# Expert stage of a fused cross-attention and mixture-of-experts kernel: wide units over both batches, and a written-out order on each engine

## The chip, the cores and the metric

One Trainium2 chip, all 8 NeuronCores. Each core works on two of the 16 batches, with the weights repeated on every core, and no core talks to another. The metric is the device time of the slowest core in microseconds (us), the median of several runs. The engines are TensorE (PE; its weight loads are shown as PEld), VectorE (DVE), ScalarE (ACT), GpSimd (POOL) and SyncE (SP), which issues most DMAs.

## The reference, cut to what matters

```
x = x + tanh(g_xattn) * attention_and_ff(layernorm(x), ctx)     # x: (16, 256, 128), ctx: (16, 1601, 128)
x = x + tanh(g_ffn)  * moe(layernorm(x))

def moe(x):                                   # 8 experts, d = 128, h = 512
    probs = softmax(x @ router_w.T)
    topv, topi = top_k(probs, 2);  topv /= topv.sum() + 1e-9
    cw  = sum(one_hot(topi, 8) * topv)        # token x expert
    h   = gelu(einsum('td,edh->teh', x, w1))
    y   = einsum('teh,ehd->ted', h, w2)
    return einsum('te,ted->td', cw, y)
```

All eight experts are computed for every token, and their outputs are weighted with cw, which is zero for all but two of them.

## The kernel before, in words

Products are made with a high and a low part of each operand (hi x hi + hi x lo + lo x hi), so that each product of a block takes three matmuls.

The kernel is one long software pipeline of slots. Slots 0 to 103 (NS = 104) are the attention: 8 rounds (two batches, four groups of heads) of 13 key tiles. Slots 104 to 119 (END = 120) are the experts: slot q of that stage is expert q % 8 of batch q // 8. I write In(q, 0) and In(q, 1) for the two halves of `expert_in` (line 1205: 2 blocks of 128 hidden rows, 6 matmuls with 256 columns each), Out(q) for `expert_out` (line 1225: 12 matmuls with 256 columns), and gelu(q, half) for `gelus` (line 536), which reads each half twice: once into the rounded high part (`hid_hi`, lines 541 and 550) and once in full (`P32`, lines 547 and 555). The low part is the difference: DVE makes that of half 0 (`low_hidden`, line 901) and GpSimd that of half 1 (line 648). The In halves go to a ring of three PSUM banks, the hidden buffers are a ring of two slots (so gelu(q) waits for Out(q - 2), by `y_mm`), and the output of the experts goes to two further banks in pairs, freed by the weighting on DVE (`weighted`, line 921: one multiply of 512 elements for two experts, one add of 512, and a last add of 256 for each batch).

Beside the slots run jobs, each of which takes one of three further PSUM banks: TensorE makes something there (`side`), ScalarE or DVE reads it (`evacuate`). For each batch, those of this study follow one another: otr (transpose the attention output), wo (output projection, 8 matmuls for the last half), str (transpose back, then the residual add at line 877 and the statistics), the normalization of the tokens on DVE (`norm_tokens`, line 762, six parts), zt (transpose the normalized tokens; ScalarE and DVE make z_hi and z_lo, which every In reads), lt and ltr (router logits and their transpose, then exp on ScalarE at line 505, which needs another activation table than gelu), `route` on DVE (line 796, six parts: softmax, top two), cwt (transpose the weights), four picks (broadcast the weights of two experts each), and outt (transpose the result, residual add, store).

The order is static. `plan` gives the slots of the attention their jobs by costs; in the expert stage the slots of jobs are fixed by a list: otr 0, wo 1, str 2, zt 5, lt 6, ltr 7, cwt 10, picks 11 to 12, outt 10 and 17, all of batch 1 but the first outt; the last two picks of batch 0 are at 0 and 1. TensorE's loop (line 1254) issues in slot s In(s + 2, 0), Out(s), In(s + 2, 1) and then the jobs. DVE's loop (line 966) issues in slot s the evacuations of the jobs of s - 1, `weighted` in every second slot, then what `beside` (line 937) lists (splitting expert weights, `norm_tokens`, `route`), then `low_hidden` of the next slot. ScalarE's loop (line 559) issues gelu of the next slot, with the evacuations between its halves. Each engine works strictly in its order, with waits on semaphores.

Of the kernel before, what the change touches and what calls it, by code (L numbers as in the profile page):

```python
# [27 lines left out]
B = 16 // CORES  # L28
# [25 lines left out]
NS = R * KT  # L54
NQ = B * E
END = NS + NQ
YLAG = 3
LAST = END + YLAG
# [27 lines left out]

def _place_jobs():
# [3 lines left out]
    for r in range(R):  # L91
        at(r + 1, 2, "otr", r)
        if r + 2 < R:
            at(r, 6, "q", r + 2)
# [15 lines left out]
    at(8, 0, "pick", 0, 2)  # L110
    at(8, 1, "pick", 0, 3)

    FIXED.pop(NS + 2)
    at(R - 1, 7, "wo", 1, 0)
    for q, job in ((0, ("otr", R - 1)), (1, ("wo", 1, 1)), (2, ("str", 1)), (5, ("zt", 1)), (6, ("lt", 1)),
                   (7, ("ltr", 1)), (10, ("cwt", 1)), (11, ("pick", 1, 0)), (11, ("pick", 1, 1)),
                   (12, ("pick", 1, 2)), (12, ("pick", 1, 3)), (E + YLAG - 1, ("outt", 0)),
                   (NQ + YLAG - 2, ("outt", 1))):
        FIXED.setdefault(NS + q, []).append(job)

# [9 lines left out]
def plan():  # L130
    jobs = [list(FIXED.get(s, [])) for s in range(LAST + 1)]
    vector, tensor = [8] * (LAST + 1), [25] * (LAST + 1)
# [32 lines left out]
def build(nc, x, ctx_in, ln, gates_in, Wq, Wkv, Wo, Wff1, Wff2, router_wT, w1, w2, out):  # L165
    stack = ExitStack()
    with stack:
# [76 lines left out]
        yw, pair_sum = (cnT[:, 2 * N * i:2 * N * (i + 1)].rearrange("p (q n) -> p q n", n=N) for i in range(2))  # L244
# [63 lines left out]
        def expert_output(q):  # L308
            return O[:, q // 2 % 2, q % 2 * N:(q % 2 + 1) * N]
# [39 lines left out]
        with nc.Block() as block:  # L349
# [64 lines left out]
            def _(act):  # L414
# [144 lines left out]
                for s in range(LAST):  # L559
                    for half in range(2):  # L560
                        if s + 1 < NS:
                            exps(s + 1, half)
                        elif s + 1 < END:
                            gelus(s + 1 - NS, half)
                        for job, n in JOBS[s - 1] if s and half == 0 else []:
                            evacuate(job, n)

# [84 lines left out]
            def _(dve):  # L652
# [268 lines left out]
                def weighted(j):  # L921

                    b, k = divmod(j, E // 2)
                    here = AT[("pick", b, k)][1]
                    dve.wait_ge(job_bank(here)[1], here // JRING + 1)
                    dve.wait_ge(y_mm, 2 * j + 2)
                    dst = yw if k else pair_sum
                    dve.tensor_tensor(dst, O[:, j % 2, :].rearrange("p (q n) -> p q n", n=N),
                                      cwB[b][:, 2 * k:2 * k + 2, :], ALU.mult).then_inc(y_used, 1)
                    dve.drain()  # L930
                    if k:
                        dve.tensor_tensor(pair_sum, pair_sum, yw, ALU.add)
                        dve.drain()
                    if k == E // 2 - 1:
                        dve.tensor_tensor(acc[:, b, :], pair_sum[:, 0, :], pair_sum[:, 1, :], ALU.add).then_inc(acc_done, 1)

                def beside(s):
# [12 lines left out]
                    for b in range(B):  # L950
# [3 lines left out]
                        elif b and after_str - 1 <= s < after_str + 1:  # L954
                            for part in range(3 * (s - after_str + 1), 3 * (s - after_str + 2)):
                                norm_tokens(b, part)
                        per = 1 if b == 0 else 3
                        if after_ltr <= s and (s - after_ltr) * per < 6:
                            for part in range((s - after_ltr) * per, (s - after_ltr) * per + per):
                                route(b, part)  # L960
# [5 lines left out]
                for s in range(LAST + 1):  # L966
                    if s + 1 < NS:
                        low_probabilities(s + 1)
                    elif s + 1 == NS:
# [7 lines left out]
                    j, odd = divmod(s - NS - YLAG, 2)  # L977
                    if not odd and 0 <= j < NQ // 2:
# [316 lines left out]
```

## Time and profile before

| | |
|---|---|
| median of 3 runs | 427.93 us (427.14 to 428.5) |
| span of the profiled execution, slowest core (7) | 424.8 us |
| spans of the eight cores | 417.2 to 424.8 us |
| time outside the span (median less span) | 3.1 us |
| TensorE, VectorE, ScalarE, GpSimd busy | 83%, 80%, 70%, 49% of the span |
| chain that ended last | TensorE 47%, VectorE 25%, ScalarE 8%, GpSimd 5% |

The profiled execution's own time isn't shown apart from its span, so the 3.1 us compare the span with the median of the other runs. The expert stage begins on this core at 352 us, with the first In (In(0, 0), issued two slots ahead), and the last matmul of an Out ends at 419.1 us. In a timeline the duration of a matmul is from its start to its result, which overlaps the next one; what a matmul costs in a stream is the distance from start to start.

### The profile page before, as it was taken

What the parts mean: (1) busy time and instruction counts of PE and PEld (TensorE: products, weight loads), DVE (VectorE), ACT (ScalarE), POOL (GpSimd) and SP (SyncE); (2) the same over time, 40 slices, a digit from 0 to 9 for tenths busy, and PEclk for the clock granted to TensorE, in tenths of its full rate; (3) what the DMA queues carried; (4) which work ended last, traced back from release to release, by engine and by line L of the source; (5) the groups of instructions that cost most, each with busy time, mean ns of one, the idle gap of its engine ahead of it and who ended that gap; (6) DMA issues with size and microseconds to landing.
All of it is one profiled execution on the core that took longest, in us unless ns stands there. A gap on an engine that the chain in (4) does not pass through costs nothing.

```text
span 424.8 us, 9648 instructions; the slowest of 8 cores (417.2 to 424.8 us)
## 1 busy us (share of the span) xinstructions
PE 354.7 (83%) x3786; PEld 279.7 (66%) x3786; DVE 337.8 (80%) x690; ACT 298.3 (70%) x574; POOL 207.0 (49%) x167
## 2 busy tenths in 40 slices
PE   0179898778999889899999899899686788979784
PEld 0146466656777567687788688688464567978783
DVE  3897879879979689986995887897978999574844
ACT  1285347667788689789987788889666757636771
POOL 3422245377678445565665556556444543323322
PEclk9998969989999899999999999999989889989998
DMA  7314029210010003000000100100000000000000
GB/s 197 85 35 132 2 31 302 67 26 2 2 26 3 2 2 65 2 4 19 9 2 2 26 3 2 27 2 3 2 2 0 2 3 2 0 2 0 2 14 12
DMA packets 6361, 11.86 MB, mean 28 GB/s; under 512 B 1322, under 2 KB 4140, under 8 KB 6316
## 3 DMA queue, kind: packets, MB, share of 16 engines
q1 hardware_dynamic: 5260, 7.06, 6.8%
q0 software_dynamic: 1056, 4.19, 3.7%
q8 instruction: 30, 0.49, 0.4%
q14 instruction: 15, 0.12, 0.1%
HBM read 8.00 MB, written 0.26 MB: 19 GB/s over the span
## 4 chain that ended last, share of the span: by engine, by line
PE 47%; DVE 25%; ACT 8%; issue 7%; POOL 5%; DVEq 4%; POOLq 2%; DMA 2%; ACTq 0%
PE PS L1172 8%; PE PS L1088 7%; PE PS L1173 6%; DVE cm L857 5%; DVE PL L898 4%; PE PS L1196 4%; POOL PL L637 4%; PE PS L1239 4%; PE PS L1200 3%; PE PS L1198 3%; PE PS L1222 3%; DVE w_lo L843 2%; DVEq L842 2%; DMA ctx_sb<-ctx_dram 2%; ACT P L533 1%
## 5 line engine op out<-in xcount | busy, mean ns | idle before, releaser
L637 POOL TENSOR_TENSOR PL<-P,PH 128x640 f16<-128x640 f32 (+1 forms) x104 | 152.5, 1467 | 121.0 <-ACT P L533 120.6
L857 DVE TENSOR_REDUCE cm<-PS 128x1 f32<-128x400 f32 x224 | 118.3, 565 | 17.2 <-PE PS L1088 15.9
L1196 PE MATMUL PS<-VH,PH 128*128 128x65 f16 (+1 forms) x832 | 91.1, 198 | 16.2 <-DVE PL L898 10.1
L1172 PE MATMUL PS<-QH,K 128*128 128x512 f32 (+1 forms) x208 | 98.7, 474 | 3.9 <-ACT P L533 3.9
L1196 PEld LDWEIGHTS PS<-VH,PH 128*128 128x128 f16 (+1 forms) x832 | 76.0, 99 | 39.2 <-DVE PL L898 15.3
L898 DVE TENSOR_TENSOR PL<-P,PH 128x384 f16<-128x384 f32 (+1 forms) x104 | 78.7, 756 | 19.9 <-ACT P L525 18.6
L1198 PE MATMUL PS<-VL,PH 128*128 128x64 f16 (+1 forms) x832 | 89.9, 195 | 0.0
L1200 PE MATMUL PS<-VH,PL 128*128 128x65 f16 (+1 forms) x832 | 89.6, 195 | 0.0
L1173 PE MATMUL PS<-QL,K 128*128 128x512 f32 (+1 forms) x208 | 85.0, 408 | 0.0
L529 ACT ACTIVATE PH<-PS 128x512 f16<-128x512 f32 (+1 forms) x104 | 63.0, 606 | 26.7 <-PE PS L1173 26.0
L1088 PE MATMUL PS<-K,QH 128*128 128x400 f32 x224 | 72.2, 374 | 10.0 <-DVE cm L857 7.2
L1198 PEld LDWEIGHTS PS<-VL,PH 128*128 128x128 f16 (+1 forms) x832 | 77.8, 100 | 0.0
L1200 PEld LDWEIGHTS PS<-VH,PL 128*128 128x128 f16 (+1 forms) x832 | 77.8, 99 | 0.0
L520 ACT ACTIVATE PH<-PS 128x512 f16<-128x512 f32 (+1 forms) x104 | 63.9, 615 | 14.1 <-PE PS L1173 14.0
L525 ACT ACTIVATE P<-PS 128x512 f32<-128x512 f32 (+1 forms) x104 | 64.8, 623 | 6.7 <-DVE PL L898 4.5
L1088 PEld LDWEIGHTS PS<-K,QH 128*128 128x128 f32 x224 | 43.3, 194 | 31.8 <-DVE cm L857 19.5
L533 ACT ACTIVATE P<-PS 128x512 f32<-128x512 f32 (+1 forms) x104 | 63.0, 606 | 0.0
L1172 PEld LDWEIGHTS PS<-QH,K 128*128 128x128 f32 (+1 forms) x208 | 40.1, 193 | 11.8 <-ACT P L533 6.8
L1173 PEld LDWEIGHTS PS<-QL,K 128*128 128x128 f32 (+1 forms) x208 | 40.4, 194 | 2.4 <-issue 0.7
L648 POOL TENSOR_TENSOR QL<-P,QH 128x512 fp32r<-128x512 f32 x16 | 21.9, 1368 | 40.8 <-ACT P L555 40.8
L1239 PE MATMUL PS<-QH,w_hi 128*128 128x256 f32 x64 | 19.0, 296 | 4.9 <-DVE QL L903 4.2
L541 ACT ACTIVATE QH<-PS 128x512 fp32r<-128x512 f32 x16 | 9.6, 601 | 18.8 <-PE PS L1239 18.8
(179 smaller groups left out, 563.7 us busy)
## 6 DMA issues: line engine op xcount, KB each, us to landing
w_raw<-w_dram POOLq DMA_DIRECT2D x2, 2048.0 KB, 16.5
QH<-QH SPq DMA_DIRECT2D x8, 256.0 KB, 3.0
ctx_sb<-ctx_dram SPq DMA_DIRECT2D x2, 768.0 KB, 6.4
K<-K SPq DMA_DIRECT2D x2, 416.0 KB, 3.9
wq_sb<-Wq_dram SPq DMA_DIRECT2D x1, 512.0 KB, 8.2
w_raw<-Wff_dram SPq DMA_DIRECT2D x1, 512.0 KB, 7.5
wo_sb<-Wo_dram SPq DMA_DIRECT2D x1, 512.0 KB, 9.4
QL<-mxT SPq DMA_DIRECT2D x32, 1.0 KB
```

Source lines behind the costliest of these rows:

```text
L520: nc.scalar.activation(PH[0:kp, s % PRING, 0:CH], half_bank(s, 0)[0:kp, :], ACT.Exp, scale=SCALE).then_inc(exp_done, 1)
L525: nc.scalar.activation(P32[0:kp, s % 2, 0:CH], half_bank(s, 0)[0:kp, :], ACT.Exp, scale=SCALE).then_inc(exp_done, 1)
L533: nc.scalar.activation(P32[0:kp, s % 2, CH:GC], half_bank(s, 1)[0:kp, :], ACT.Exp, scale=SCALE).then_inc(exp_done, 1)
L637: nc.gpsimd.tensor_tensor(PL[0:kp, s % PRING, LOWD:GC], P32[0:kp, s % 2, LOWD:GC], PH[0:kp, s % PRING, LOWD:GC], ALU.subtract).then_inc(lo ...
L857: dve.tensor_reduce(cm[:, m // MC, m % MC:m % MC + 1], bank[:, 0:MCHUNKS[m % MC][1]], AX.X, ALU.max).then_inc(free, 1)
L898: dve.tensor_tensor(PL[0:kp, s % PRING, 0:LOWD], P32[0:kp, s % 2, 0:LOWD], PH[0:kp, s % PRING, 0:LOWD], ALU.subtract).then_inc(lo_dve, 1)
L1088: mm = pe.matmul(bank[:, 0:w], QH[:, col:col + P], K1[r // G][:, c0:c0 + w], start=True, stop=True)
L1172: pe.matmul(bank, K1[b][:, ks], QH[:, c0:c0 + CH], start=True, stop=False)
L1173: pe.matmul(bank, K2[b][:, ks], QL[:, c0:c0 + CH], start=False, stop=True).then_inc(scores_done, 1)
L1196: pe.matmul(O[:, half, o0:o0 + DH + 1], hi, VH[0:kp, b, kt, :], start=(kt == 0 and k == 0), stop=False, skip_group_check=True)
L1198: pe.matmul(O[:, half, o0:o0 + DH], hi, VL[0:kp, b, kt, :], start=False, stop=False, skip_group_check=True)
L1200: mm = pe.matmul(O[:, half, o0:o0 + DH + 1], lo, VH[0:kp, b, kt, :], start=False, stop=(kt == KT - 1), skip_group_check=True)
```

## The change

The 16 slots of the stage get another content, by a list of units (expert, batch or both, first slot, slots):

- slots 0 to 2: experts 0 to 2 of batch 0 alone ("narrow", one slot each, as before);
- slots 3 to 12: experts 3 to 7, two slots each, on both batches at once ("wide": each matmul has 512 columns; In(q, u) is one block with 3 matmuls, Out(q) is two blocks with 6 matmuls, and the two slots of a unit add up in one bank);
- slots 13 to 15: experts 0 to 2 of batch 1 (narrow).

`weighted` works by unit: a multiply of 256 elements for each batch of it, and one add (of 256, or of 512 when both batches have a sum already), straight into `acc`. The loops over the slots end at slot 103 on DVE and TensorE and at 104 on ScalarE, and what follows is written out. `plan`'s costs below slot 104 stay as they are.

```diff
+NARROW = 3
+def _units():
+    out = [(e, 0, e, 1) for e in range(NARROW)]
+    out += [(e, None, NARROW + 2 * (e - NARROW), 2) for e in range(NARROW, E)]
+    return out + [(e, 1, NQ - NARROW + e, 1) for e in range(NARROW)]
+UNITS = _units()
+SLOT = {q0 + i: (n, i) for n, (e, b, q0, width) in enumerate(UNITS) for i in range(width)}
...
+    FIXED[NS] = [("otr", R - 1), ("wo", 1, 1), ("str", 1), ("zt", 1), ("pick", 0, 2), ("pick", 0, 3), ("lt", 1),
+                 ("ltr", 1), ("cwt", 1), ("pick", 1, 1), ("pick", 1, 2), ("pick", 1, 3), ("pick", 1, 0), ("outt", 0),
+                 ("outt", 1)]
...
+        def expert_output(n):
+            return O[:, n % 2, 0:N if UNITS[n][1] is not None else B * N]
...
+                evacuate_late("otr", R - 1)
+                gelus(2, 0)
+                gelus(2, 1)
+                evacuate_late("zt", 1)
+                gelus(3, 0)
+                evacuate_late("pick", 0, 2)
+                gelus(3, 1)
+                evacuate_late("pick", 0, 3)
+                evacuate_late("lt", 1)
+                gelus(4, 0)
+                gelus(4, 1)
+                gelus(5, 0)
+                evacuate_late("ltr", 1)
+                gelus(5, 1)
+                gelus(6, 0)
+                gelus(6, 1)
+                gelus(7, 0)
+                evacuate_late("cwt", 1)
+                gelus(7, 1)
+                for q in range(8, NQ):
+                    gelus(q, 0)
+                    if q < 12:
+                        evacuate_late("pick", 1, (q - 7) % (E // 2))
+                    gelus(q, 1)
...
+                def weighted(n):
+                    e, only, q0, width = UNITS[n]
+                    dve.wait_ge(y_mm, q0 + width)
+                    batches = range(B) if only is None else [only]
+                    for i, b in enumerate(batches):
+                        here = AT[("pick", b, e // 2)][1]
+                        dve.wait_ge(job_bank(here)[1], here // JRING + 1)
+                        fresh = n == (NARROW if b else 0)
+                        ins = dve.tensor_tensor(acc[:, b, :] if fresh else yw[:, b, :],
+                                                expert_output(n)[:, i * N:(i + 1) * N], cwB[b][:, e, :], ALU.mult)
+                    ins.then_inc(y_used, 1)
...
+                low_hidden(1)
+                weighted(0)
+                evacuate_late("wo", 1, 1)
+                low_hidden(2)
+                evacuate_late("str", 1)
+                for part in range(6):
+                    norm_tokens(1, part)
+                weighted(1)
+                evacuate_late("zt", 1)
+                low_hidden(3)
+                weighted(2)
+                for part in range(NS - SPLIT_AT, 2 * E):
+                    split_experts(part)
+                low_hidden(4)
+                evacuate_late("ltr", 1)
+                for q in range(5, 8):
+                    low_hidden(q)
+                    for part in range(2 * q - 10, 2 * q - 8):
+                        route(1, part)
+                weighted(NARROW)
+                for q in range(8, NQ + 2):
+                    if q < NQ:
+                        low_hidden(q)
+                    n, half = SLOT[q - 2]
+                    if n > NARROW and half == UNITS[n][3] - 1:
+                        weighted(n)
+                    if q >= NQ:
+                        evacuate_late("outt", q - NQ)
...
-                    if b == 0 and u == 0:
+                    if n < E and part == 0 and u == 0:
                         pe.wait_ge(w_split, 2 * e + 2)
-                    if e == 0 and u == 0:
-                        here = AT[("zt", b)][1]
+                    if q in (0, NARROW) and u == 0:
+                        here = AT[("zt", q // NARROW)][1]
...
-                    if q >= 4:
-                        pe.wait_ge(y_used, q // 2 - 1)
+                    if n >= 2:
+                        pe.wait_ge(y_used, n - 1)
...
+                expert_in(2, 0)
+                side_late("otr", R - 1)
+                expert_out(0)
+                side_late("wo", 1, 1)
+                expert_in(2, 1)
+                side_late("str", 1)
+                expert_out(1)
+                expert_out(2)
+                side_late("zt", 1)
+                expert_in(3, 0)
+                side_late("pick", 0, 2)
+                expert_in(3, 1)
+                side_late("pick", 0, 3)
+                expert_in(4, 0)
+                side_late("lt", 1)
+                expert_in(4, 1)
+                for q in range(3, NQ):
+                    if q + 2 < NQ:
+                        expert_in(q + 2, 0)
+                    expert_out(q)
+                    if q == 3:
+                        side_late("ltr", 1)
+                    elif q == 5:
+                        side_late("cwt", 1)
+                    elif 6 <= q < 10:
+                        side_late("pick", 1, (q - 5) % (E // 2))
+                    elif q == NQ - 2:
+                        side_late("outt", 0)
+                    if q + 2 < NQ:
+                        expert_in(q + 2, 1)
+                side_late("outt", 1)
```

## Rows read from the trace of the kernel before

**Rows 1.** The page's first line: the spans.
```profile
span 424.8 us, 9648 instructions; the slowest of 8 cores (417.2 to 424.8 us)
```

**Rows 2.** Waits of TensorE, 352 to 425 us: us in total, times, longest.
```profile
PE PS L1239 <- DVE QL L903: 4.2, 2, 3.0
PE PS L1147 <- DVE cwc L833: 3.0, 2, 1.8
PE PS L1127 <- DVE acc L935: 2.2, 1, 2.2
PE PS L1222 <- ACT P L555: 1.5, 1, 1.5
PE PS L1222 <- DVE z_lo L886: 1.0, 1, 1.0
PE PS L1239 <- POOL QL L648: 0.6, 1, 0.6
```

**Rows 3.** Groups by line and form, TensorE, 351.9 to 424.8 us; one of six alike.
```profile
L1239 PE MATMUL PS<-QH,w_hi 128*128 128x256 f32 x64 | 19.0, 296 | 4.9 <-DVE QL L903 4.2 <-POOL QL L648 0.6
```

**Rows 4.** Timeline of TensorE: start, us, form; the last two pairs bound runs of matmuls.
```profile
303.71 0.39 PE L1172 MATMUL PS<-QH,K 128*128 128x512 f32 x1
303.94 0.40 PE L1173 MATMUL PS<-QL,K 128*128 128x512 f32 x1
...
376.97 0.55 PE L1239 MATMUL PS<-QH,w_hi 128*128 128x256 f32 x1 [3.00 <-DVE QL L903]
...
380.30 0.29 PE L1222 MATMUL PS<-z_hi,w_hi 128*128 128x256 f32 x1
...
385.74 0.28 PE L1239 MATMUL PS<-QH,w_hi 128*128 128x256 f32 x1
...
387.04 0.28 PE L1239 MATMUL PS<-QH,w_lo 128*128 128x256 f32 x1
```

**Rows 5.** Timeline of ScalarE, 383 to 393 us.
```profile
383.05 0.60 ACT L541 ACTIVATE QH<-PS 128x512 fp32r<-128x512 f32 x1 [1.02 <-PE PS L1239]
...
384.76 0.63 ACT L555 ACTIVATE P<-PS 128x512 f32<-128x512 f32 x1
...
391.96 1.28 ACT L505 ACT_TABLE_LOAD   x1 [0.28 <-DVE logits L893]
```

**Rows 6.** Stretches: length, busy of PE, PEld, DVE, ACT, POOL; granted clock, DMA share, GB/s.
```profile
376.00:384.00 8.00, 6.91 (x44) 6.70 (x44) 4.82 (x14) 3.01 (x6) 1.32 (x2) 0.79 0.01 2
```

**Rows 7.** Timeline of DVE: the end of the stage and the last route parts.
```profile
399.79 0.17 DVE L791 TENSOR_REDUCE r<-sel 128x2 f32<-128x16 f32 x1
...
400.69 1.16 DVE L823 TENSOR_SCALAR r<-r 128x2 f32<-128x2 f32 x1
...
402.74 0.18 DVE L833 TENSOR_TENSOR cwc<-sel,cwc 128x16 f32<-128x16 f32 x1
...
419.19 0.69 DVE L928 TENSOR_TENSOR cnT<-PS,PH 128x512 f32<-128x512 f32 x1 [0.58 <-PE PS L1239]
...
420.74 0.43 DVE L935 TENSOR_TENSOR acc<-cnT 128x256 f32<-128x256 f32 x1
```

**Rows 8.** Timeline of DVE, 370 to 379 us.
```profile
370.45 0.48 DVE L877 SCALAR_TENSOR_TENSOR x_sb<-PS,gates,x_sb 128x256 f32<-128x256 f32 x1 [1.48 <-PE PS L1127]
...
371.43 0.67 DVE L928 TENSOR_TENSOR cnT<-PS,cwB 128x512 f32<-128x512 f32 x1
372.24 0.80 DVE L320 TENSOR_TENSOR small<-stats 128x2 f32<-128x2 f32 x1
...
374.84 1.22 DVE L346 SCALAR_TENSOR_TENSOR small<-small 128x2 f32<-128x2 f32 x1
376.13 0.69 DVE L903 TENSOR_TENSOR QL<-P,QH 128x512 fp32r<-128x512 f32 x1
...
378.15 0.60 DVE L774 TENSOR_SCALAR zn<-x_sb,small 128x128 f32<-128x128 f32 x2
```

**Rows 9.** Timeline of GpSimd, 374 us.
```profile
374.78 1.26 POOL L648 TENSOR_TENSOR QL<-P,QH 128x512 fp32r<-128x512 f32 x1 [1.76 <-ACT P L555]
```

More of the change, by code:

```diff
@@ L91, in _place_jobs @@
     for r in range(R):
-        at(r + 1, 2, "otr", r)
+        if r + 1 < R:
+            at(r + 1, 2, "otr", r)
         if r + 2 < R:
@@ L109, in _place_jobs @@
     at(7, 12, "pick", 0, 1)
-    at(8, 0, "pick", 0, 2)
-    at(8, 1, "pick", 0, 3)
-    FIXED.pop(NS + 2)
     at(R - 1, 7, "wo", 1, 0)
[L115 to L119, printed above, removed]
+    FIXED[NS] = [("otr", R - 1), ("wo", 1, 1), ("str", 1), ("zt", 1), ("pick", 0, 2), ("pick", 0, 3), ("lt", 1),
+                 ("ltr", 1), ("cwt", 1), ("pick", 1, 1), ("pick", 1, 2), ("pick", 1, 3), ("pick", 1, 0), ("outt", 0),
+                 ("outt", 1)]
 _place_jobs()
@@ L130, in plan @@
 def plan():
-    jobs = [list(FIXED.get(s, [])) for s in range(LAST + 1)]
-    vector, tensor = [8] * (LAST + 1), [25] * (LAST + 1)
+    jobs = [list(FIXED.get(s, [])) for s in range(NS + 1)]
+    vector, tensor = [8] * (NS + 1), [25] * (NS + 1)
     for s in range(NS):
@@ L558, in _ @@
                 exps(0, 1)
-                for s in range(LAST):
+                for s in range(NS + 1):
                     for half in range(2):
@@ L919, in divide @@
                             ALU.mult).then_inc(o_evac, 1)
[L921 to L929, printed above, removed]
-                    dve.drain()
[L931 to L935, printed above, removed]
+                def weighted(n):
[9 more added lines that the diff above has]
+                    ins.then_inc(y_used, 1)
+                    dve.drain()
+                    if n == 0:
+                        return
+                    b0, b1 = (0, 1 if n == NARROW else B) if only is None else (only, only + 1)
+                    ins = dve.tensor_tensor(acc[:, b0:b1, :], acc[:, b0:b1, :], yw[:, b0:b1, :], ALU.add)
+                    if n in (E - 1, len(UNITS) - 1):
+                        ins.then_inc(acc_done, 1)
+                    dve.drain()
                 def beside(s):
@@ L953, in beside @@
                             norm_tokens(b, s - after_str)
[L954 to L960, printed above, removed]
+                        if b == 0 and after_ltr <= s < after_ltr + 6:
+                            route(b, s - after_ltr)
                 group_shift(0, 2)
@@ L965, in _ @@
                 low_probabilities(0)
-                for s in range(LAST + 1):
+                for s in range(NS):
                     if s + 1 < NS:
                         low_probabilities(s + 1)
-                    elif s + 1 == NS:
+                    else:
                         low_hidden(0)
@@ L976, in _, with evacuate_late @@
                         divide(s // KT)
-                    j, odd = divmod(s - NS - YLAG, 2)
-                    if not odd and 0 <= j < NQ // 2:
-                        weighted(j)
                     beside(s)
-                    if NS <= s < END - 1:
-                        low_hidden(s + 1 - NS)
+                def evacuate_late(*job):
+                    evacuate(job, AT[job][1])
+                low_hidden(1)
[26 more added lines that the diff above has]
+                        evacuate_late("outt", q - NQ)
             @block.tensor
@@ L1216, in expert_in @@
                         pe.wait_ge(exp_done, 2 * (2 * (NS + q) + u - SRING + 1))
-                    cols = tokens_of(b)
-                    for k in (2 * u, 2 * u + 1):
-                        bank = half_bank(NS + q, u)[:, k % 2 * N:(k % 2 + 1) * N]
+                    cols = tokens_of(b) if b is not None else slice(0, TOKENS)
+                    for k in (2 * u, 2 * u + 1) if b is not None else (2 * part + u,):
+                        bank = half_bank(NS + q, u)
+                        if b is not None:
+                            bank = bank[:, k % 2 * N:(k % 2 + 1) * N]
                         ws = slice(k * P, (k + 1) * P)
@@ L1245, in ahead @@
                         scores(s, u)
-                    elif s < END:
+                    else:
                         expert_in(s - NS, u)
@@ L1253, in _ @@
                         ahead(s, u)
-                for s in range(LAST):
+                for s in range(NS):
                     jobs = JOBS[s]
```

39 lines of the change are left out of this document (21 added, 18 removed).

## The prediction

> **What bounds the kernel now.** I read the spans of the cores first: 424.8 us on the slowest, 417.2 on the fastest [rows 1]. The median of the runs, 427.93, is 3.1 above the profiled span, so I sum changes against 424.8 and carry the 3.1 over unchanged. Next the waits of TensorE from 352 us on, the expert stage: six waits that I count, 3.0 + 1.5 + 1.2 + 1.2 + 1.0 + 0.6 us, and 2.2 before the last transposes [rows 2] (L1239 has two, 3.0 and so 1.2; of L1147's 3.0 one, 1.8, lies before 352.2 and is not touched, so 1.2 is the later one). The reader is to see that TensorE otherwise streams: the stage is 384 expert matmuls, of which one of six groups stands in [rows 3], and twelve of them, an Out(q), start within 1.30 us and so take 118 ns each [rows 4]. A slot of 24 is 2.83 us. Other engines have slack: after Out(q-1) ends at T, ScalarE runs gelu(q+1) from T + 0.1 to T + 2.3 (L541 at 383.05, L555 ends at 385.39 [rows 5]), while TensorE needs Out(q+1) only at T + 4.3. So time in this stage is TensorE's stream plus its waits plus its slow clock: after the 3.0 us wait, 15 steps take 3.33 us instead of 1.77 (376.97 to 380.30, [rows 4]), 1.5 us lost at the 1.2 GHz level (granted clock 0.79 over those 8 us, [rows 6]). Up to slot 0 of the stage both kernels issue the same work, since the jobs planned below slot 104 stay.
>
> **Term 1, width.** Before: 384 matmuls of 256 columns. After: 144 of 256 and 120 of 512, the same 98,304 columns. In the attention stage a 512-column matmul with the same kind of operand starts 0.23 us before the next [rows 4]; two of 256 are 0.236. That is at most 120 x 0.006 = 0.7 us; with the rounding of 10 ns in the rows I take 0, bounds -1.3 (if the 11 ns by which 118 exceeds 256 columns at 2.4 GHz is a fixed cost of each matmul, 120 of them go) and +0.5. The Trainium skill, "TensorE: Matmul & The Clock Gate", section "Back-to-back issue gap", gives columns / 2.4 GHz plus 2.5 ns for each, by which the term would be -0.3 us; the trace's steps are wider than that.
>
> **Term 2, the weighting.** DVE multiplied and added pairs at 512 elements; now it works in pieces of 256, slightly more of it in all, beside matmuls. What counts is after the last Out: before, multiply, add and final add from 419.19 to 421.17 [rows 7], 1.98 us. After, a multiply and an add of 256, 0.43 each with one gap of 0.08: 0.94. **-1.05 us.** The batch-0 output now leaves just ahead of batch 1's; its DVE step sits ahead of the last weighting but beside Out(15): 0, at worst +0.5 if the two stores collide.
>
> **Term 3, the batch-1 chain (otr, wo, str, normalize, zt).** The wide units read both batches, so In(3) now needs z of batch 1; before, that was In(8). Between str and zt TensorE has only Out(1) and Out(2), 2.83 us. The DVE chain from str's evacuation (370.45) to the end of zn (378.75) took 8.30. Out of it go the weighting (371.43 to 372.24), low_hidden (376.13, 0.6) and two collisions with GpSimd (0.65 in the 0.80 us L320, 1.06 in the 1.22 us L346, which ran while GpSimd's 374.78 operation did) [rows 8, 9]: 5.2 remain. After, one such collision falls into it (GpSimd's low part of slot 2, a 1.26 us operation, comes just then), 1.1, plus 0.3 of low_hidden(2) and handover: 6.6. Wait 3.8, against 3.0 before at Out(4), which disappears: **+0.8** (bounds -0.3 without the collision, +1.8 with two). The following wait for z_lo, 1.0, is the same. The clock falls as it did after the 3.0 us wait: 0.
>
> **Term 4, ltr and the table loads.** ScalarE needs two table loads for the router's exp, of 1.28 us each, with the exp about 2.8 us (the first: [rows 5]). Before it cost TensorE 1.5. Now DVE reaches ltr late, behind weighted(2), the last two weight splits and low_hidden(4): about 1.5 after TensorE has issued it. From ltr TensorE has In(5,1), In(6,0), Out(4), In(6,1), 3.5 us, and then In(7,0) needs the bank that gelu(5,1) frees: 1.5 (DVE late) + 0.3 (its two small steps) + 2.8 (ScalarE) + 1.1 (the two reads of gelu(5,1)), 5.7 us after ltr. Wait 2.2: **+0.7** (0 to +1.5).
>
> **Term 5, cwt, the largest.** TensorE's text is Out(5), cwt, In(7,1). cwt waits for route(1, 5) on DVE. DVE's order is low_hidden(6), route 2 and 3, low_hidden(7), route 4 and 5. low_hidden(7) needs gelu(7,0), and that needs Out(5), since the hidden buffers are a ring of two. So from the end of Out(5) there pass at least 0.1 + 1.1 (gelu pair) + 0.65 (low_hidden) + 2.1 (route 4 and 5, 399.79 to 402.92 less the 1.0 that L823 lost to GpSimd [rows 7]) = 4.0 us in which TensorE has nothing, for everything is queued behind cwt. Before, the same parts ran beside Out(10) and the wait was 1.2. Moreover gelu(5,1) is late by term 4, so low_hidden(6) and route 2 and 3 end about 2.3 after Out(5), with one collision: wait 5.3. **+4.1** (bounds +2.8, +5.2). Wider than the 3.0 that was followed by the slow clock, so the same 1.5 is paid once more: **+1.4** (0 if the clock holds; +2.9 if the wait of term 4 brings it down too; the waits of 1.0 to 1.5 before did not).
>
> **Term 6, later waits.** pick(1,1) gates weighted(3), which frees the bank of Out(7): after Out(6), gelu(8,0), the copy and two multiplies take 2.7 us, TensorE has 2.2: 0.45, in place of the 1.2 before: **-0.7**. The last wait for GpSimd stays near 0.5: **-0.1**.
>
> Sum: 0 - 1.05 + 0.8 + 0.7 + 4.1 + 1.4 - 0.7 - 0.1 = +5.1. Span 429.9, time **433.0 us**.
>
> **Rivals.** (a) *Slower by less*: the cwt wait is its minimum, 4.0, and the clock holds: +5.1 - 1.3 - 1.4 = +2.4, 430.3. For it: other work may be ahead of my walk; against: a 3.0 us wait was enough for the slow level. (b) *Nothing measurable*: as (a), and the width brings its 1.3 and ltr its 0: +0.4, 428.3. It needs three low ends at once. (c) *Faster: the route is hidden.* Place: cwt. If TensorE found cwt's operand as early as before (wait 1.2, no slow clock), the sum is 5.1 - 4.1 - 1.4 = -0.4, and with no collision in term 3, -1.5: 426.4. It decides once the cwt wait is under about 2 us. Against it stands the order itself, in which low_hidden(7) comes ahead of route 4 and 5. (d) *Faster: the wide matmuls are much cheaper.* Were narrow ones bound by their weight loads and not by columns, a wide one would cost as much as one narrow, 0.118: 433.0 - 120 x 0.118 = 418.8. It outweighs the rest from 0.236 - 5.1 / 120 = 0.193 us each downward. The row at 0.23 speaks against it [rows 4]. The same section of that page of the Trainium skill tells of a measured stream of 131 ns for 512 columns; by that the term would be -12.6 us and the time 420.4; the trace disagrees by 0.10 us a matmul. (e) *The change does not do what it says*: the columns could only fail to widen if a unit were issued twice; the diff's loops cover each block once, so I give it nothing.
>
> **Chances.** Forecast, slower by 4 to 7: 0.62; (a) and what lies between, and the upper tail: 0.24; (b) 0.07; (c) 0.05; (d) 0.02. About 0.3%, 1.3 us, is what a measurement of this kernel can tell from no change. Faster 0.07, same 0.07, slower 0.86. Range: low end with the minimum of term 5, the clock held, and the low width bound partly in: 429.5; high end with terms 4 and 5 at their upper bounds and a second slow stretch: 5.1 + 0.8 + 1.1 + 1.5 = 8.5, rounded down to a little, 436.3.
>
> **What would show it.** In the profile after: a PE wait on the L1147 successor (cwt) of 4 to 5.5 us, the longest of the stage, in the middle of the slots, followed by 3 us at 1.2 GHz; a wait of about 3.8 at the zn transposes and 1.0 before In(3); 512-column steps of 0.23 us; about 2 us at In(7,0) released by ScalarE; a tail from the last Out to the end shorter by 1. Wrong if the cwt wait is below 2 us, if 512-column steps are below 0.2, or if a wait that I do not name exceeds 1.5.

## The result and the profile after

The changed kernel takes 436.81 us (median of four runs), the kernel before 427.98 in the same comparison: ratio 1.0196, 95% interval 1.0152 to 1.0241, so slower by 8.4 us with an interval of 6.5 to 10.3. I had forecast 433.0 and a range of 429.5 to 436.3. The direction was right, the size was too small, and the median lies just outside the range. Of the runs one, at 454.37, had four cores of one die at a lower clock; it is left out of the ratio.

In this document "the stage" is the time from the start of the first In to the result of the last Out, and "the tail" what follows to the end of the span. They can be read on every core, and are far steadier than the whole: the attention part ahead of the stage, the same program in all kernels here, takes until 344.5 to 352.0 us on the eight cores before and until 341.8 to 354.1 after.

| | stage, eight cores (median) | tail | slow clock in the stage |
|---|---|---|---|
| before | 66.9 to 67.4 (67.1) | 5.7 | 3.1 to 3.5 us |
| after | 74.1 to 75.2 (74.4) | 5.3 to 5.4 | 8.6 to 9.4 and 2.5 to 2.9 us |

Stage and tail together are 7.0 us longer, of the 8.4 that the runs show. Five cores of the changed kernel enter the stage at the slow clock; the three that do not have stages of 74.1, 74.2 and 74.8. The profile after, on its slowest core, 0:

```profile
span 434.4 us, 9427 instructions; the slowest of 8 cores (421.4 to 434.4 us)
```

The waits of TensorE after, 353 us to the end (columns as in [rows 2]):

```profile
PE PS L1209 <- DVE cwc L868: 6.7, 2, 4.8
PE PS L1193 <- DVE zn L809: 3.2, 1, 3.2
PE PS L1189 <- DVE acc L972: 2.0, 1, 2.0
PE PS L1287 <- ACT P L562: 1.3, 1, 1.3
PE PS L1287 <- issue: 1.0, 1, 1.0
PE PS L1309 <- POOL QL L683: 0.3, 1, 0.3
PE PS L1309 <- DVE acc L965: 0.2, 1, 0.2
```

L1209 is cwt, and its 4.8 is the longest wait of the stage, where [rows 2] has 1.2 (6.7 less 4.8 is the wait of batch 0's cwt, which both kernels have). L1193 is zt (3.2), and the "issue" of 1.0 is the wait for z_lo. In the timeline of TensorE after, the first columns are start and duration:

```profile
354.11 0.36 PE L1287 MATMUL PS<-z_hi,w_hi 128*128 128x256 f32 x1
...
372.00 0.41 PE L1193 MATMUL PS<-ident,zn 128*128 128x128 f32 x2 [3.21 <-DVE zn L809]
373.39 0.77 PE L1287 MATMUL PS<-z_hi,w_hi 128*128 128x512 f32 x1 [0.98 <-issue]
373.96 0.63 PE L1287 MATMUL PS<-z_lo,w_hi 128*128 128x512 f32 x1
374.38 0.63 PE L1287 MATMUL PS<-z_hi,w_lo 128*128 128x512 f32 x1
374.94 0.58 PE L1216 MATMUL PS<-cwT,pick 16*128 16x256 f32 x1
...
382.61 0.54 PE L1309 MATMUL PS<-QH,w_hi 128*128 128x512 f32 x1
382.99 0.39 PE L1309 MATMUL PS<-QL,w_hi 128*128 128x512 f32 x1
383.22 0.40 PE L1309 MATMUL PS<-QH,w_lo 128*128 128x512 f32 x1
...
396.72 0.59 PE L1209 MATMUL PS<-ident,cwc 128*16 128x128 f32 x2 [4.83 <-DVE cwc L868]
...
428.66 0.28 PE L1309 MATMUL PS<-QH,w_lo 128*128 128x256 f32 x1
```

The steps of 512 columns are 0.42 us from 373.96 on and 0.23 at 382.99. So for 9.4 us behind the wait TensorE works without another wait, at half speed. The stretches view says the same (columns as in [rows 6], where the kernel before has 0.79 over 8 us):

```profile
372.00:384.00 12.00, 11.02 (x30) 7.33 (x30) 6.42 (x11) 5.90 (x12) 2.86 (x2) 0.57 0.00 0
396.00:400.00 4.00, 3.28 (x9) 2.64 (x10) 0.77 (x4) 1.46 (x3) 0.22 (x1) 0.57 0.00 0
```

DVE around the cwt wait, and at the end, with one GpSimd row:

```profile
390.44 0.90 DVE L938 TENSOR_TENSOR QL<-P,QH 128x512 fp32r<-128x512 f32 x1 [1.98 <-ACT P L554]
...
393.83 0.69 DVE L938 TENSOR_TENSOR QL<-P,QH 128x512 fp32r<-128x512 f32 x1
...
426.73 1.47 DVE L972 TENSOR_TENSOR acc<-acc,cnT 128x256 f32<-128x256 f32 x1
...
429.44 0.48 DVE L912 SCALAR_TENSOR_TENSOR x_sb<-PS,gates,x_sb 128x256 f32<-128x256 f32 x1 [0.15 <-issue]
429.84 0.41 DVE L965 TENSOR_TENSOR cnT<-PS,PH 128x256 f32<-128x256 f32 x1
```

```profile
426.64 1.28 POOL L683 TENSOR_TENSOR QL<-P,QH 128x512 fp32r<-128x512 f32 x1 [1.79 <-ACT P L562]
```

The row at 390.44 is low_hidden(6): DVE stood idle for 2.0 us before it, with four route parts still to do. The row at 393.83 is low_hidden(7), and it did not wait. At the end the last Out is done at 428.94, and the last weighting starts at 429.84, since an add that ran while GpSimd's operation did (1.47 us instead of 0.42), a weighting and the residual add of batch 0 stand ahead of it.

### The profile page after: what moved, and what is told of

The parts are those of the page before. It is cut to its first block, busy times and chain, and to the rows that moved or that the text cites. A ratio compares the mean times of both kernels' runs of the same rounds, so it can differ in the third digit from the quotient of the medians.

```text
span 434.4 us, 9427 instructions; the slowest of 8 cores (421.4 to 434.4 us)
## 1 busy us (share of the span) xinstructions
PE 360.4 (83%) x3666; PEld 276.6 (64%) x3666; DVE 340.5 (78%) x700; ACT 297.6 (69%) x574; POOL 205.5 (47%) x167
## 4 chain that ended last, share of the span: by engine, by line
PE 48%; DVE 26%; ACT 8%; issue 6%; DVEq 5%; POOL 3%; DMA 2%; POOLq 1%; SPq 0%; ACTq 0%
PE PS L1234 7%; PE PS L1150 7%; PE PS L1235 6%; DVE cm L892 6%; PE PS L1287 5%; DVE PL L933 5%; PE PS L1258 4%; PE PS L1309 3%; PE PS L1262 3%; PE PS L1260 3%; POOL PL L672 3%; DMA wkv_sb<-Wkv_dram 2%; DVE w_lo L878 2%; PE PS L1051 2%; ACT PH L536 1%
## 5 line engine op out<-in xcount | busy, mean ns | idle before, releaser
L672 POOL TENSOR_TENSOR PL<-P,PH 128x640 f16<-128x640 f32 (+1 forms) x104 | 150.9, 1452 | 120.9 <-ACT P L540 120.6
L1150 PE MATMUL PS<-K,QH 128*128 128x400 f32 x224 | 70.8, 373 | 10.7 <-DVE cm L892 9.1
L938 DVE TENSOR_TENSOR QL<-P,QH 128x512 fp32r<-128x512 f32 x16 | 12.2, 762 | 12.8 <-ACT P L554 12.3
L1287 PE MATMUL PS<-z_hi,w_hi 128*128 128x256 f32 (+1 forms) x44 | 18.2, 414 | 2.3 <-ACT P L562 1.3
```

The costliest lines, as they stand in the source:

```text
L672: nc.gpsimd.tensor_tensor(PL[0:kp, s % PRING, LOWD:GC], P32[0:kp, s % 2, LOWD:GC], PH[0:kp, s % PRING, LOWD:GC], ALU.subtract).then_inc(lo ...
L1150: mm = pe.matmul(bank[:, 0:w], QH[:, col:col + P], K1[r // G][:, c0:c0 + w], start=True, stop=True)
```

## The experiments

Each is the changed kernel with one edit unless it says otherwise. Single runs of one kernel varied by several us, so I read mainly the stage on eight cores; each ratio is to the kernel before. The timed differences come out larger than those of stage and tail in most runs, and in three the interval does not hold what stage and tail show: e10 (6.1 us timed, 2.3 in stage and tail), e11 (3.4 and 1.1) and e15 (6.4 and 3.4). What is over lies outside stage and tail, where the program is the same, and no run here shows why.

**Route and cwt.** e2 moves one low_hidden:

```diff
-                for q in range(5, 8):
-                    low_hidden(q)
-                    for part in range(2 * q - 10, 2 * q - 8):
-                        route(1, part)
+                low_hidden(5)
+                route(1, 0)
+                route(1, 1)
+                low_hidden(6)
+                for part in range(2, 6):
+                    route(1, part)
+                low_hidden(7)
```

> DVE does route 2 to 5 in one go after low_hidden(6), and low_hidden(7) after them, so cwt no longer depends on Out(5). Theory A (the prediction's chain Out(5), gelu(7,0), low_hidden(7), route 4 and 5 bounds the cwt wait of 4.8 us): the wait falls to about 2.3 us, and the slow clock after it goes; 3 to 4 us less than the changed kernel. Theory B (DVE is held at low_hidden(6) already, by gelu(6,0), which stands behind the two table loads; Out(5) adds nothing): the wait falls by the 0.6 us of one low_hidden, to 4.2, the slow clock stays, and the time falls by 0.6.

The cwt wait, on core 0:

```profile
PE PS L1212 <- DVE cwc L868: 4.2, 1, 4.2
```

The wait fell by 0.6 us, the stage to 73.6 to 74.5 (median 73.8). Ratio 1.0184 (1.0127 to 1.0240). These are theory B's numbers: the chain through Out(5) that I had made the floor of this wait did not bound it. e3 puts all of route ahead of low_hidden(6):

```diff
-                low_hidden(6)
-                for part in range(2, 6):
+                for part in range(2, 6):
                     route(1, part)
+                low_hidden(6)
                 low_hidden(7)
```

> DVE does all six route parts right after low_hidden(5), then low_hidden(6) and (7). Theory B (DVE held at low_hidden(6)): the route ends 5.3 us after its start instead of 9.4, about 4 us earlier, the cwt wait falls from 4.8 to 0.5 to 1.0 and no slow clock follows it: 4.5 to 5.5 us less than the changed kernel. Rival: low_hidden(6), now 2.5 us later, holds gelu(8,0) and Out(6): a new wait of 1.5 us or more before Out(6) or at pick(1,1), and the gain is 3 or less.

```profile
PE PS L1210 <- DVE cwc L868: 2.5, 1, 2.5
```

Stage 70.3 to 70.7, so 4.0 less, and no core has a slow stretch after cwt. Ratio 1.0078 (1.0018 to 1.0137). The wait itself fell by 2.3 only, not by 4: route took 7.2 us (381.27 to 388.43 on core 0), as two GpSimd operations now fell into it. The rest of the gain goes with the slow stretch. The 4.0 lie between the theory's 4.5 and the rival's 3, and the rival's new wait before Out(6) did not come.

**Width.** e4 issues each wide matmul as two:

```diff
-                    for k in (2 * u, 2 * u + 1) if b is not None else (2 * part + u,):
+                    for k, i in [(2 * u, 0), (2 * u + 1, 1)] if b is not None else [(2 * part + u, 0), (2 * part + u, 1)]:
...
+                        for i in range(1 if b is not None else 2):
+                            at = cols if b is not None else slice(i * N, (i + 1) * N)
```

> The changed kernel with each 512-column matmul issued as two of 256 columns, one for each batch, into the same bank, so that only the width is undone and the order stays. Theory A (width is worth nothing, the columns cost the same): within 0.7 us of the changed kernel, all waits as in it, steps of 0.118 us. Rival B (wide matmuls cost or save): 120 wide ones at a step 10 ns off would show as 1.2 us or more. For the slow stretch after zt: if the width lengthens it, it is 3 to 4 us here; if not, 8.6 to 9.4 as in the changed kernel.

Stage 74.2 to 75.0 (74.3 against 74.4), with the slow stretch at 8.8 to 9.4. Ratio 1.0165 (1.0110 to 1.0220). The width is worth nothing that can be measured, and does not lengthen the slow stretch.

**The tail.** e6 moves the last residual adds behind the last weighting, and weighted(8) ahead of low_hidden(15):

```diff
-                    if q < NQ:
+                    if q < NQ - 1:
                         low_hidden(q)
...
-                    if q >= NQ:
-                        evacuate_late("outt", q - NQ)
+                    if q == NQ - 1:
+                        low_hidden(q)
+                evacuate_late("outt", 0)
+                evacuate_late("outt", 1)
```

> Only the end is changed: on DVE weighted(8) stands before low_hidden(15) and the residual add of batch 0 after the last weighted. Theory (term 2 of the prediction, 1.05 us, was right, but DVE was not free for it, since an add that GpSimd held, weighted(9) and the residual add ran behind the last Out): the last weighted starts 0.1 us after the last Out ends instead of 0.9, and the time from the end of the last Out to the end of the span falls from 5.3 to 5.5 us to 4.5 to 4.8. Rival (the two stores, now issued closer together, collide): it stays above 5.1.

The tail is 4.4 to 4.5, 0.9 less, so the forecast for it held. But low_hidden(15) now came late, Out(15) waited 1.8 us for it instead of 0.3, and the stage grew by 0.9 to 75.3: ratio 1.0190 (1.0128 to 1.0252), nothing gained. A later last Out by itself leaves less of DVE's work behind it, so this run alone doesn't show that term 2 was to be had.

**The slow stretch after zt.** The picks of batch 0 are matmuls with 16 rows, thin beside the Ins. e1 moves them:

```diff
                 expert_in(3, 0)
-                side_late("pick", 0, 2)
                 expert_in(3, 1)
-                side_late("pick", 0, 3)
                 expert_in(4, 0)
                 side_late("lt", 1)
                 expert_in(4, 1)
+                side_late("pick", 0, 2)
+                side_late("pick", 0, 3)
```

> The changed kernel has a stretch at 1.2 GHz of 8.6 to 9.4 us after the wait for zt, in all eight cores, though TensorE streams in it; the kernel before had 3.1 to 3.5 us after a wait of 3.0. In that stretch stand the two picks of batch 0 (matmuls with 16 rows) between the wide Ins. Here they are issued after In(4,1), behind lt; the waits ahead of the stretch stay as they are. Theory A (the thin picks between the Ins keep the clock down): the stretch falls to 3 to 4.5 us and the time by 2 to 3 us against the changed kernel, to a ratio of 1.013 to 1.016 against the kernel before (the changed one had 1.020). Rival B (the length is set by the longer wait ahead of it, 3.2 + 1.0 us, or by the wide matmuls): the stretch stays at 8.5 or more and the ratio at 1.018 to 1.022.

The stretch fell to 5.2 to 6.0 us, between the two theories, and some 1.7 us of the fall are the picks' own time at the slow clock, which no longer lies in it. The stage fell to 72.9 to 73.8 (73.2). But the stretch after cwt, 2.5 to 2.9 us in the changed kernel, grew to 4.2 to 4.6 us, though nothing had changed around it and its wait was still 4.8. Ratio 1.0180 (1.0116 to 1.0243). e7 moves lt behind In(4,1) as well, and e5 puts the picks ahead of zt, into the wait:

```diff
                 expert_out(2)
+                side_late("pick", 0, 2)
+                side_late("pick", 0, 3)
                 side_late("zt", 1)
                 expert_in(3, 0)
-                side_late("pick", 0, 2)
                 expert_in(3, 1)
-                side_late("pick", 0, 3)
```

> As e1, and lt (three matmuls with an 8-column result side) also behind In(4,1): four wide Ins follow one another after the wait for z_lo, with nothing thin between, and the waits ahead stay 3.2 and 1.0. Theory A (thin matmuls between the Ins keep the clock down): the slow stretch falls from 5.2 to 6.0 us in e1 to the 3.1 to 3.5 of the kernel before, and the stage to 72 or less. Rival (a stretch of whole Ins starts as late in any case, as the gap with zt in it was 4.5 us long): it stays at 5 or more, as in e1.

> The stage, from the first In to the end of the last Out, took 74.1 to 75.2 us on the eight cores of the changed kernel, 66.9 to 67.4 on those of the kernel before. Here the two picks of batch 0 stand between Out(2) and zt, so that they fill 0.9 us of the wait for zn. Theory A (the wait decides whether the clock falls; 2.5 us in e3 did not bring it down, 3.0 did): the wait becomes 2.3, no slow stretch follows, the stage becomes 69.5 to 71. Rival (the zt transposes and the 1.0 us after them count as part of the gap): the clock falls all the same, a slow stretch of 3 to 6 us stays, the stage becomes 72 to 73.5.

e7: 5.4 to 5.5 us on seven cores and 2.9 on the eighth, stage 73.0 to 73.7 (the eighth 75.8), ratio 1.0144 (1.0072 to 1.0217). e5: waits of 2.5 and 1.0 us, the clock fell all the same, for 5.2 to 5.7 us; stage 73.3, ratio 1.0161 (1.0090 to 1.0231). Both are the rival's numbers: moving lt brought nothing, and a wait of 2.5 us, harmless at cwt in e3, with one of 1.0 behind it, was enough here.

Then the price. e9 and e10 fill the waits with useless wide matmuls (their results are overwritten by the next In):

```diff
+                def fill(q, u, count):
+                    pe.wait_ge(gelu_done, 2 * (2 * q + u - SRING + 1))
+                    for _ in range(count):
+                        pe.matmul(half_bank(NS + q, u), w1_hi[:, 0, 0:P], w2_hi[:, 0, :], start=True, stop=True)
...
+                fill(3, 0, 13)
                 side_late("zt", 1)
+                fill(3, 0, 4)
...
+                        fill(7, 1, 20)
                         side_late("cwt", 1)
```

> The changed kernel with useless matmuls of 512 columns in the waits: 13 ahead of the zt transposes and 4 behind them, into the bank that In(3,0) overwrites; at 0.233 us each they end as the waits end. Theory C (the slow clock after the zt wait costs about 4 us of the stage): no slow stretch after zt, the stage falls from 74.1 to 75.2 to 69.5 to 71.5, and TensorE then waits longer at In(7,0), for the table loads are what they were. Rival D (the slow clock hides work that ScalarE and DVE need the time for anyway, and what it costs comes back as waits): the stage falls by less than 1.5.

> As e9, and 20 such matmuls ahead of cwt, in its wait of 4.8 us. The slow stretch of 2.5 to 2.9 us after cwt goes. If the whole price of the slow clock is what the prediction missed, the stage is 1.2 to 1.5 below that of e9, about 69: then of the 7.3 us by which the changed kernel's stage is longer than 67.1, some 5.5 are the slow clock and 2 the waits.

e9 (without the last of the three): stage 72.4 to 72.9, no slow stretch after zt, but one of 5.0 to 5.5 us after cwt, and 2.0 instead of 1.3 us of waiting for the table loads. That lies between theory C and rival D. Ratio 1.0165 (1.0111 to 1.0220). e10, on core 0:

```profile
PE PS L1287 <- ACT P L562: 2.0, 1, 2.0
PE PS L1189 <- DVE acc L972: 2.0, 1, 2.0
PE PS L1309 <- DVE QL L938: 0.4, 1, 0.4
PE PS L1209 <- DVE cwc L868: 0.3, 1, 0.3
```

The 4.8 us in front of cwt are now full: the timeline of TensorE has

```profile
381.07 4.71 PE L1344 MATMUL PS<-w_hi 128*128 128x512 f32 x20
386.09 0.38 PE L1209 MATMUL PS<-ident,cwc 128*16 128x128 f32 x2 [0.30 <-DVE cwc L868]
```

so cwt comes no earlier than 5.0 us after Out(5) all the same. Seven cores have no slow stretch behind a wait, and the stage is 69.9 to 70.0 there; on the eighth (71.1) the clock fell after the 2.0 us wait for the table loads. Ratio 1.0142 (1.0098 to 1.0185). So the slow clock costs the changed kernel's stage 4.4 us (74.4 less 70.0; 4.2, 4.2 and 4.9 on its three cores that enter the stage at the fast clock, as all of e10's do). For the kernel before, e12 and e16 fill its wait of 3.0 us ahead of Out(4), and e16 also the one of 1.15 ahead of Out(12):

```diff
+                    if s in (NS + 4, NS + 12):
+                        at, count = (AT[("zt", 1)][1], 12) if s == NS + 4 else (AT[("outt", 1)][1], 4)
+                        spare, free = job_bank(at)
+                        pe.wait_ge(free, at // JRING)
+                        for _ in range(count):
+                            pe.matmul(spare, w1_hi[:, 0, 0:P], w2_hi[:, 0, :], start=True, stop=True)
```

> The kernel before with 12 such matmuls in its wait of 3.0 us ahead of Out(4). The slow stretch of 3.1 to 3.5 us behind it goes: the stage falls from 67.1 by 1.5 us to 65.6, ratio 0.996. If what it costs comes back as a longer wait for zt (1.05 us), the stage stays within 0.5 of 67.1.

> e12 with 4 more useless wide matmuls in the wait of 1.15 us ahead of Out(12), where the clock fell on four of eight cores. Theory (that wait brought it down there): all eight cores stay fast, stage 65.5 to 65.8 on each, against 66.9 to 67.4 in the kernel before, ratio 0.995 to 0.998. Rival (it falls at another wait of 1.2 to 1.5 us instead): some cores keep a slow stretch of 3 us and a stage of 67.

e12: four cores without a slow stretch and with a stage of 65.6 to 65.8; on the other four the clock fell after the 1.15 us wait instead, for 3.4 to 3.6 us, and the stage was 67.1 to 67.7. Ratio 1.0007 (0.9965 to 1.0049). e16: no slow stretch behind a wait on any core, stage 65.6 to 65.7 on six cores and 66.1 on the two that begin the stage slow. On core 0, e16 first, then the kernel before:

```profile
349.00:385.00 36.00, 34.56 (x292) 31.84 (x292) 26.30 (x54) 24.04 (x47) 13.10 (x9) 1.00 0.00 1
```

```profile
344.00:380.00 36.00, 31.96 (x265) 29.94 (x265) 25.69 (x53) 22.19 (x43) 12.02 (x9) 0.93 0.00 1
```

The granted clock is 1.00 over the 36 us in which the kernel before had 0.93. Ratio 0.9946, interval 0.9907 to 0.9986: faster than the kernel before by 2.3 us (0.6 to 4.0), of which stage and tail show 1.7, and so faster than the changed kernel too.

**What makes it long.** Three more runs on the length of the slow stretch. e13 is e1 with two matmuls of 128 rows and 256 columns where each pick had stood; e15 is the kernel before with thin matmuls put into its slow stretch; e14 is the changed kernel with the four fills behind zt alone.

```diff
                 expert_in(3, 0)
+                full(262, 2)
                 expert_in(3, 1)
+                full(262, 2)
                 expert_in(4, 0)
```

```diff
+                        if q == 4 and k in (0, 2):
...
+                            for i in range(2):
+                                pe.matmul(spare[:, i * N:(i + 1) * N], pick[:, i, :], cwT[:, :], start=True, stop=True)
```

> The order of e1 (picks behind In(4,1)), with two useless matmuls of 128 rows and 256 columns in each of the two places where the changed kernel has a pick. Theory A (what counts is that the picks are thin, 16 rows): the slow stretch is as in e1, 5 to 6.5 us. Rival (it is the place of the rise in time, not the kind of work): 8.6 to 9.4, as in the changed kernel, which has the same number of columns there.

> The kernel before with two useless pick matmuls (16 rows) after the first and after the third block of Out(4), inside its slow stretch of 3.1 to 3.5 us. Theory A (thin matmuls in the stretch keep the clock down): it grows by more than the 0.9 to 1.4 us that the four take themselves, to 6 us or more. Rival: 3.1 to 4.5.

> The changed kernel with 4 useless wide matmuls behind the zt transposes alone, so that the wait of 3.2 us stays and that of 1.0 goes (at the slow clock they take 1.7 us, so that In(3,0) comes up to 0.8 later). Theory E (the 1.0 us wait, coming in the slow state, puts the rise off): the slow stretch, counted from the fills, is 3 to 5 us. Rival (only the 3.2 us counts, and what follows from In(3,0) on): the rise comes where it came before, 9 us after the zt transposes or more.

e13: 5.0 us on seven cores and 3.3 on one, stage 73.3 to 73.5, ratio 1.0189 from two runs (1.0034 to 1.0345). e15: 6.7 to 10.1 us, stage 69.7 to 71.4 where the kernel before has 67.1, ratio 1.0150 (1.0101 to 1.0199). The timeline of e15, core 1:

```profile
372.74 0.55 PE L1239 MATMUL PS<-QH,w_hi 128*128 128x256 f32 x1 [3.00 <-DVE QL L903]
...
373.65 0.79 PE L1245 MATMUL PS<-cwT,pick 16*128 16x256 f32 x2
...
382.17 0.41 PE L1239 MATMUL PS<-QL,w_hi 128*128 128x256 f32 x1
...
382.60 0.28 PE L1222 MATMUL PS<-z_hi,w_hi 128*128 128x256 f32 x1
382.72 0.28 PE L1222 MATMUL PS<-z_lo,w_hi 128*128 128x256 f32 x1
```

After the same wait of 3.00 us as in [rows 4], the steps are still long at 382.17, 9.4 us later; in the kernel before they are short after 3.3. Four thin matmuls did that, and their own time is some 1.7 us of it at the slow clock. With full matmuls where the picks had stood in the changed kernel (e13) the long stretch does not come. So it is the kind of matmul and not the place. Whether the few rows do it is not shown apart from the short pauses that come with them: each pair of picks takes 0.4 us more from start to start than two full matmuls of 256 columns do at the slow clock, and the full ones make no such pause. Nor is the length fixed by the matmuls alone: the same program gave 6.7 to 7.1 us on some cores of e15 and 9.8 to 10.1 on others. e14: the clock rose about 3.3 us after the zt transposes, so that only the fills and In(3,0) were slow, although the picks stood where they always had. The stage is 73.2 to 73.6, and the slow stretch after cwt again longer (3.8 to 4.6 us); on four cores it began ahead of cwt, after the wait of 2.0 us at In(7,0). So the wait of 1.0 us, which the fills take away, has a part in it too. Ratio 1.014 with an interval that holds everything (0.9881 to 1.0399).

**Put together.** e8 joins e3, e5 and e6 and puts cwt between In(8,0) and Out(6), where it was between Out(5) and In(7,1); e11 adds fills around zt, puts low_hidden(6) between route 3 and 4 and undoes the half of e6 that cost (the order on DVE below is e11's, the place of cwt is in both):

```diff
                 low_hidden(5)
+                for part in range(4):
+                    route(1, part)
+                low_hidden(6)
+                route(1, 4)
+                route(1, 5)
+                low_hidden(7)
...
+                    if q == 6:
+                        side_late("cwt", 1)
                     expert_out(q)
```

> Everything that helped, together: route whole (e3, stage 70.4), picks ahead of zt (e5), the end (e6), and cwt issued after In(8,0), ahead of Out(6), with its copy on ScalarE behind gelu(7,1). Each wait and slow stretch is then as long as theory has it: cwt wait 2.5 falls to 1.0, no slow stretch: stage 65 to 67.5, tail 4.7, so 2 to 4 us below the kernel before, ratio 0.991 to 0.996. Rival (what is saved at one place is waited for at the next, ScalarE's table loads and DVE's route being a chain of their own): stage 68.5 or more and a ratio of 1.00 or above.

> e8 with 10 and 4 such matmuls around zt, low_hidden(6) between route 3 and route 4 (Out(6) waited 1.3 us for it), low_hidden(15) ahead of weighted(8) again (Out(15) waited 1.8 us), and only the last residual adds moved. Stage 65.5 to 67.5 and 5.0 behind it: 70.5 to 72.5 from the first In to the end of the span, against 72.8 in the kernel before: ratio 0.993 to 1.000. If the chain of ltr, table loads and route bounds it, 73 or more.

e8: stage 68.5 to 70.6 (70.0), tail 4.6, ratio 1.0037 (1.0005 to 1.0070). e11: stage 69.0 to 69.6, tail 4.9, 1.0079 (1.0044 to 1.0114). Together 74.6 and 73.9 against 72.8 in the kernel before, so the rival of e8 held: with the cwt wait shorter (1.1 in e8, on five cores), Out(6) waited 1.3 for low_hidden(6), and in e11 cwt waited 2.5, Out(4) 1.6 and In(7,0) 2.0 again. In e11 the wait of 2.5, after which the clock had held in e3, was followed by 2.8 us at the slow clock on every core. On core 1:

```profile
383.68 0.59 PE L1212 MATMUL PS<-ident,cwc 128*16 128x128 f32 x2 [2.52 <-DVE cwc L868]
383.92 0.78 PE L1312 MATMUL PS<-QH,w_hi 128*128 128x512 f32 x1
384.49 0.63 PE L1312 MATMUL PS<-QL,w_hi 128*128 128x512 f32 x1
384.92 0.63 PE L1312 MATMUL PS<-QH,w_lo 128*128 128x512 f32 x1
```

On three cores of e8 the clock fell after the 2.0 us at In(7,0), and the waits of 1.1 and 1.3 are gone there. One of them, core 4, whose stretch behind zt is as long as on the others, has a stage of 68.7 us against 69.8 to 70.2 on the five cores where the clock held: a slow stretch just ahead of waits need not lengthen the stage. On the evidence of these runs the units do not beat the slots.

## Why the prediction was off, step by step

- **Term 1 (width, 0):** held. e4 differs from the changed kernel by 0.1 us of stage. So neither the fixed cost of 11 ns a matmul nor a wide matmul at the price of a narrow one, rival (d), is there. By the Trainium skill's 131 ns for a matmul of 512 columns ("TensorE: Matmul & The Clock Gate", "Back-to-back issue gap") the wide ones would have saved an estimated 12.6 us; the trace, with steps of 0.23 us, disagrees with it here.
- **Term 2 (-1.05):** the tail fell by 0.3. The step "beside Out(15): 0" was wrong: DVE's add took 1.47 us beside GpSimd's operation and the residual add did not fit ahead of the last Out's end. Of the saving, e11, where only the residual adds stand later, has 0.8 (a tail of 4.9 against 5.7).
- **Term 3 (+0.8):** the waits are 3.2 and 1.0 against 3.0 and 1.05, +0.1; the collision cost less than one whole operation. **"The clock falls as it did after the 3.0 us wait: 0" is the step that failed.** The stretch was 9 us, not 3.3: the picks stood in it (with full matmuls there it was 5.0, e13), and so did the wait of 1.0 us (with it filled 3.3, e14).
- **Term 4 (+0.7):** 1.3 against 1.5 in the changed kernel, -0.1, but 2.0, +0.5, in e9 and e10: TensorE came late to it because it was slow.
- **Term 5 (+4.1):** 4.8 against 1.2, +3.6. The size was nearly right and the named chain was not: I took Out(5), gelu(7,0) and low_hidden(7) for the floor, but DVE was held at low_hidden(6), a slot earlier, by ScalarE's table loads, which I had only added on top (route 2 and 3 ended 1.9 us after Out(5), where I had 2.3). e2 and e3 tell the two apart. The slow clock after it (+1.4) came as forecast, 2.5 to 2.9 us long.
- **Term 6 (-0.8):** 0.2 and 0.3 against 1.15 and 0.6, -1.2.

Of the clock I had counted +1.4; the fills price it at 4.4 in the changed kernel and 1.5 in the kernel before (67.1 less 65.6), so +3.0. Without it the stage differs by 4.3 and the tail by -0.3, together +4.0, and my other terms sum to +3.75. So the mis-sized term of the sum is the slow clock, by 1.6 us, and then the tail, by 0.7. The prices by the fills are good to some 0.3 us, by the spread of the cores. In e10, where the clock holds, the waits (filled or not) differ from those of the kernel before by 0.2 (zt and z_lo), 0.5 (ltr), 0.4 (a new one at Out(4)), 3.8 (cwt) and -1.2 (term 6), which is 3.7 of the 4.3; part of what the slow clock takes is thus given back by shorter waits, 4.8 instead of 5.0 and 1.3 instead of 2.0.

All this makes 7.0; the remaining 1.4 of the measured 8.4 are not in the stage. They can lie ahead of it: the last core to begin the stage does so at 354.1 us in the profile after and at 352.0 before, and in the other kernels here at 350.3 to 357.3, with the same program. The interval of the result holds 7.0. My bound for a longer slow clock was put on the wait of term 4, not on the zt wait.

None of the rivals (a) to (d) came about: (a) and (b) had the clock holding, (c) fell to the cwt wait of 4.8, (d) to e4. What came was the upper tail, which I had put together with (a) at 0.24 and for which I had named no mechanism at the zt wait.

What stays open is the length of the stretch after cwt: 2.5 to 2.9 us in the changed kernel, 3.3 to 3.7 in e2, 4.2 to 4.6 in e1 and 5.0 to 5.5 in e9, with the same wait or nearly so and the same matmuls behind it. It must come from something earlier, and no run here shows what. Part of the price of 4.4 us depends on it: e1 and e9 shortened the first stretch and got a longer second one.

## What to carry to other kernels

A wait on TensorE can cost, besides its length, a stretch at half speed behind it; before giving that stretch a length from another place in the trace, look at what TensorE issues in it, and keep thin matmuls (few rows) and further waits out of it. Where a job's operand comes from another engine, issue it as late as its readers allow, and find the binding link by walking back on that engine to where it stood idle, not by the longest dependency one can name. In the kernel before, 16 useless matmuls in two waits brought more than the whole reordering.

## What the runs showed of the hardware

- After waits of about 3 us the slow stretch was 3.1 to 3.5 us with full matmuls in it and 6.7 to 10.1 with four 16-row matmuls among them (before, e15); with picks between wide matmuls 8.6 to 9.4, with full ones there 5.0, on one core 3.3 (after, e13).
- The clock fell after a wait of 1.15 us on four cores of e12, and on none in the kernel before, where the same wait came 30 us after another slow stretch; it held over 2.5 us in e3, fell at 2.5 in e11 and at 2.5 and 1.0 in e5, and at 2.0 on one core of e10 and three of e8. The Trainium skill, "TensorE: Matmul & The Clock Gate", section "Why this matters for your kernels", advises to keep idle gaps between bursts short lest the clock fall. By that rule filling a gap should pay, and the trace agrees (e16, 65.6 against 67.1 us of stage); a single length of gap that decides is not what the runs show.
- A 512-column matmul costs what two of 256 do, within 0.2 us of stage for 120 of them (after and e4, on cores with slow stretches of one length).
